# RWKV layer with a routed mixture of experts: block-by-block second GEMMs, a bank for the last half, other filler counts and dropped rows on three engines

## The diff under test

`second` takes feature block f outermost and waits for each block's activation by itself. `cv` is split into `cva` (blocks 0 and 1) and `cv` (2 and 3), and its last post uses the bank `ps_vr` in place of `ps_cv`. The filler groups `keep` go from 9 to 16 (four matmuls each, as before), 7 of them behind the last `oh` and 9 ahead of it; `WARM` goes from 7 to 5. Dropped rows of chunks 0 to 3 are scaled on GpSimd, 4 and 5 on ScalarE, 6 and 7 on VectorE (before: 0 to 5 on ScalarE, 6 and 7 on VectorE). The stage lists of all engines are in another order.

```diff
-DROP_ON_DVE = 2
+DROP_ON = "PPPPAADD"
-KEEP = [4, 4, 4, 4, 4, 4, 4, 4, 4]
-WARM = 7
+KEEP = [4] * 16
+WARM = 5
 ORDER = dict(
...
-    x3:6 cv:8 lg:6 oh:6 keep:0 x3:7 lg:7 x3:8 keep:1 lg:8 keep:2 oh:7 oh:8 keep:3 keep:4 keep:5 keep:6
-    keep:7 keep:8""",
+    x3:6 cva:8 cv:8 lg:6 keep:0 keep:1 x3:7 oh:6 keep:2 keep:3 x3:8 lg:7 keep:4 lg:8 oh:7 keep:5 keep:6 keep:7
+    keep:8 oh:8 keep:9 keep:10 keep:11 keep:12 keep:13 keep:14 keep:15""",
...
+        def mix_bank(q):
+            return ps_vr if q == NQ - 1 else ps_cv
...
+            for c in range(NCH):
+                if DROP_ON[c] != "P":
+                    continue
+                pool.wait_ge(s("dsc"), 1)
+                for q in runs[c]:
+                    pool.wait_ge(scat[q], 16 * qn[q])
+                for k in range(t0[c], t0[c] + nt[c]):
+                    last = g.tensor_scalar(rows[:, k, 0:C], rows[:, k, 0:C], dsc[:, 2, k:k + 1], 0.0, ALU.mult, ALU.add)
+                last.then_inc(drop_by["P"], 1)
...
+            def mixed_out(q, lo, hi):
+                c, j0, n = POST[q]
+                for j in range(n):
+                    for f in range(lo, hi):
+                        last = t_.matmul(mix_bank(q)[:, j * C:(j + 1) * C], kk[c % 2][:, f, (j0 + j) * TILE:(j0 + j + 1) * TILE],
+                                         wcv_sb[:, f, :], start=(f == 0 and j == 0), stop=(f == FB - 1 and j == n - 1))
+                return last
+            def cva(q):
+                c = POST[q][0]
+                pe.wait_ge(s("kka"), FB // 2 * c + 1)
+                if q == NQ - 1:
+                    pe.wait_ge(s("thr"), NCH)
+                elif q >= 1:
+                    pe.wait_ge(s("p2"), q)
+                mixed_out(q, 0, FB // 2)
             def cv(q):
-                c, j0, n = POST[q]
+                c = POST[q][0]
                 pe.wait_ge(s("kka"), FB // 2 * (c + 1))
-                if q >= 1:
-                    pe.wait_ge(s("p2"), q)
-                for j in range(n):
-                    for f in range(FB):
-                        last = t_.matmul(ps_cv[:, j * C:(j + 1) * C], kk[c % 2][:, f, (j0 + j) * TILE:(j0 + j + 1) * TILE],
-                                         wcv_sb[:, f, :], start=(f == 0), stop=(f == FB - 1))
-                last.then_inc(s("cvmm"), 1)
+                mixed_out(q, FB // 2, FB).then_inc(s("cvmm"), 1)
...
             def second(e):
                 p = e % 2
-                pe.wait_ge(s("e_g"), FB * (e + 1))
...
-                    for j in range(n):
-                        for f in range(FB):
+                    for f in range(FB):
+                        pe.wait_ge(s("e_g"), FB * e + f + 1)
+                        for j in range(n):
                             t = slice((j0 + j) * TILE, (j0 + j + 1) * TILE)
                             last = t_.matmul(e_bank(u)[:, j * C:(j + 1) * C], kk[p][:, f, t],
-                                             w2_sb[:, e, f, :], start=(f == 0), stop=(f == FB - 1))
+                                             w2_sb[:, e, f, :], start=(f == 0 and j == 0), stop=(f == FB - 1 and j == n - 1))
                     last.then_inc(s("e_y"), 1)
```

More of the change, by code:

```diff
@@ new lines @@
+    dve="""ln1:0 ln1m:0 n1:0 ln1:1 ln1m:1 ln1:2 ln1:3 ln1m:2 m1:0 m2:0 m3:0 ln1m:3 ln1:4 s:0 m1:1 m2:1 d1:0
+    ln1:5 d2:0 ln1m:4 m3:1 bv:0 aa:0 s:1 df:0 yq:0 m1:2 yy:0 d1:1 ry:0 m2:2 d2:1 ln1m:5 x1:0 m3:2 x1s:0
+    x1m:0 ln1:6 s:2 m1:3 bv:1 m2:3 aa:1 m3:3 df:1 d1:2 yq:1 xd:0 n1:1 d2:2 ck:0 x2d:0 yy:1 ry:1 s:3 bv:2
+    aa:2 x1:1 x1s:1 df:2 x2d:1 x1m:1 yq:2 ln1m:6 yy:2 d1:3 m1:4 ry:2 m2:4 d2:3 ln1:7 p2:0 x1:2 n1:2 m3:4
+    x1s:2 ck:1 n1:3 x1m:2 n1:4 s:4 ln1m:7 bv:3 zz:0 aa:3 df:3 m1:5 zs:0 m2:5 d1:4 x2d:2 yq:3 m3:5 yy:3
@@ new lines @@
+    zm:0 m1:6 ry:3 d2:4 ck:2 m2:6 x1:3 m3:6 x3:0 bv:4 x1s:3 x1m:3 aa:4 df:4 s:5 yq:4 yy:4 p2:1 ry:4 d1:5
+    s:6 zz:1 r0:0 zs:1 r1:0 x1:4 rc:0 zm:1 ri:0 x1s:4 oh:0 d2:5 x1m:4 m1:7 ck:3 m2:7 bv:5 x3:1 r2:0 m3:7
+    x2d:3 d1:6 r3:0 p2:2 d2:6 xd:1 aa:5 df:5 zz:2 yq:5 yy:5 zs:2 r0:1 xd:2 ry:5 zm:2 r1:1 rc:1 s:7 ri:1
+    xd:3 bv:6 x2d:4 x1:5 x3:2 ck:4 aa:6 oh:1 x1s:5 r4:0 x1m:5 p2:3 r2:1 df:6 xd:4 yq:6 zz:3 yy:6 d1:7
+    ry:6 zs:3 r3:1 d2:7 r0:2 x1:6 r1:2 rc:2 zm:3 n1:5 x1s:6 ck:5 x1m:6 ri:2 r4:1 oh:2 x3:3 bv:7 p2:4
@@ new lines @@
+    aa:7 r2:2 df:7 zz:4 yq:7 yy:7 zs:4 ry:7 zm:4 r3:2 r4:2 r0:3 xd:5 xd:6 x1:7 r1:3 x3:4 rc:3 ck:6 x1s:7
+    ri:3 p2:5 oh:3 x1m:7 zz:5 wl:0 r2:3 zs:5 r3:3 zm:5 r4:3 x3:5 r0:4 x2d:5 r1:4 rc:4 ri:4 x2d:6 oh:4
+    wl:1 r2:4 wl:2 r3:4 wl:3 r4:4 ck:7 wl:4 p2:6 r0:5 x2d:7 r1:5 rc:5 ri:5 oh:5 n1:6 zz:6 zs:6 zm:6 wl:5
+    r2:5 r3:5 r4:5 x3:6 wl:6 p2:7 xd:7 zz:7 wl:7 zs:7 n1:7 p2:8 zm:7 zz:8 r0:6 r1:6 zs:8 rc:6 zm:8 x3:7
+    ri:6 oh:6 r2:6 r3:6 r4:6 x3:8 r0:7 r1:7 rc:7 ri:7 oh:7 r0:8 r1:8 r2:7 rc:8 ri:8 r3:7 oh:8 r4:7 r2:8
@@ new lines @@
+    r3:8 r4:8""",
+    pe="""ln1m:0 hot:0 kmm:0 vmm:0 ln1m:1 hot:1 kmm:1 rmm:0 hot:2 ln1m:2 vmm:1 hot:3 kmm:2 rmm:1 hot:4 hot:5
+    ln1m:3 ry:0 hot:6 vmm:2 kmm:3 rmm:2 hot:7 x1m:0 vmm:3 ln1m:4 cr:0 ck:0 ry:1 kk1:0 kmm:4 rmm:3 cva:0 cv:0
+    ry:2 x1m:1 vmm:4 ln1m:5 cr:1 rmm:4 kmm:5 ln1m:6 ck:1 vmm:5 x1m:2 kmm:6 kk1:1 cr:2 ry:3 ck:2 ln1m:7
+    rmm:5 x3:0 cva:1 cv:1 lg:0 kk1:2 kmm:7 x1m:3 ry:4 vmm:6 cva:2 cv:2 oh:0 ck:3 cr:3 x3:1 kk1:3 rmm:6 lg:1 x1m:4
+    vmm:7 ry:5 cva:3 cv:3 x3:2 ck:4 oh:1 kk1:4 cr:4 rmm:7 lg:2 x1m:5 ry:6 cva:4 cv:4 ck:5 oh:2 x3:3 kk1:5 cr:5 lg:3
@@ new lines @@
+    ry:7 x1m:6 cva:5 cv:5 x3:4 ck:6 oh:3 kk1:6 cr:6 lg:4 x3:5 x1m:7 oh:4 cva:6 cv:6 lg:5 ck:7 oh:5 kk1:7 cr:7 cva:7 cv:7
+    x3:6 cva:8 cv:8 lg:6 keep:0 keep:1 x3:7 oh:6 keep:2 keep:3 x3:8 lg:7 keep:4 lg:8 oh:7 keep:5 keep:6 keep:7
+    keep:8 oh:8 keep:9 keep:10 keep:11 keep:12 keep:13 keep:14 keep:15""",
+    act="""ln1m:0 ln1m:1 m3:0 vmm:0 s:0 rmm:0 d2:0 m3:1 ln1m:2 vmm:1 s:1 x3a:0 rmm:1 d2:1 ln1m:3 m3:2 vmm:2 s:2
+    rmm:2 x1m:0 m3:3 ln1m:4 d2:2 x2a:0 x2a:1 vmm:3 kk1:0 kk2:0 s:3 rmm:3 cr:0 d2:3 x1m:1 m3:4 vmm:4
@@ new lines @@
+    ln1m:5 cr:1 s:4 x3a:1 rmm:4 ln1m:6 x2a:2 kk1:1 x1m:2 vmm:5 m3:5 kk2:1 d2:4 kk1:2 m3:6 x3:0 cr:2
+    x3a:2 ln1m:7 rmm:5 s:5 x2a:3 kk2:2 s:6 x1m:3 d2:5 r1:0 x2a:4 vmm:6 kk1:3 m3:7 x3:1 cr:3 kk2:3 rmm:6
+    d2:6 x1m:4 s:7 vmm:7 r1:1 x3:2 kk1:4 kk2:4 cr:4 x2a:5 x1m:5 d2:7 r1:2 rmm:7 kk1:5 x3:3 kk2:5 cr:5
+    x2a:6 x3a:3 x1m:6 wh:0 x3:4 r1:3 kk1:6 kk2:6 cr:6 x2a:7 wh:1 wh:2 r1:4 wh:3 x1m:7 x3:5 wh:4 wh:5
+    wh:6 wh:7 r1:5 x3a:4 kk1:7 kk2:7 cr:7 x3a:5 x3:6 x3a:6 r1:6 x3a:7 x3:7 x3:8 x3a:8 r1:7 r1:8""",
@@ L96, in rwkv_moe_kernel @@
+    pool="""ln1m:0 ln1m:1 ln1m:2 ln1m:3 ln1m:4 xx:0 x1m:0 ln1m:5 x1m:1 ln1m:6 x1m:2 xx:1 ln1m:7 zm:0 xx:2 xx:3
+    xx:4 x1m:3 xx:5 zm:1 x1m:4 zm:2 x1m:5 r4:0 xx:6 zm:3 x1m:6 r4:1 zm:4 r4:2 x1m:7 zm:5 r4:3 xx:7 r4:4
+    zm:6 r4:5 zm:7 zm:8 r4:6 r4:7 r4:8""")
 def rwkv_moe_kernel(nc, x, vecs, w_mix, w_ck, w_cv, wg, w1, w2, b2, out):
@@ L259, in rwkv_moe_kernel @@
             abin abexp th v_sb thr bv ascan df q y ry ryT x1 ln2_st ln2_mv x2nT h2T cx ck hmm relu crmm
-            thc cvmm p2 zz ln3_st ln3_mv drop x3T_mm x3T lgmm r0 r1 rexp rsum rgate rcand ridx oh rankmm
+            thc cvmm p2 zz ln3_st ln3_mv x3T_mm x3T lgmm r0 r1 rexp rsum rgate rcand ridx oh rankmm
             ohs rloc8 rloc rslot rsub sidx e_T e_x e_xlo e_w1hi e_w1lo e_h e_g e_y e_yb e_z e_st e_mv e_norm
-            e_tid newton dropv e_rstv e_sd e_rb efneg abneg""".split()
+            e_tid newton e_rstv e_sd e_rb efneg abneg""".split()
         for n_ in names:
@@ L271, in rwkv_moe_kernel @@
         x3_by = {e: sem(f"x3{e}") for e in sorted(set(X3_ON))}
+        drop_by = {e: sem(f"drop{e}") for e in sorted(set(DROP_ON))}
         scat = [sem(f"scat{q}") for q in range(NQ)]
@@ L325, in xx_done, with drop_done @@
             return xx_by[XX_ON[c]], XX_ON[:c + 1].count(XX_ON[c])
+        def drop_done(c):
+            return drop_by[DROP_ON[c]], DROP_ON[:c + 1].count(DROP_ON[c])
         def x2n_done(c):
@@ L371, in _ @@
             for c in range(NCH):
[L372 to L375, removed]
+                sp.wait_ge(*drop_done(c))
                 t = slice(t0[c], t0[c] + nt[c])
@@ L679, in drop_rows @@
                     last = a.activation(rows[:, k, 0:C], rows[:, k, 0:C], ACT.Copy, scale=dsc[:, 2, k:k + 1])
-                last.then_inc(s("drop"), 1)
-            for c in range(NCH - DROP_ON_DVE):
-                drop_rows(c)
+                last.then_inc(drop_by["A"], 1)
+            for c in range(NCH):
+                if DROP_ON[c] == "A":
+                    drop_rows(c)
             def x_hi(e):
@@ L976, in p2 @@
                 dve.wait_ge(s("thc"), c + 1)
-                v.scalar_tensor_tensor(z[q % 2][:, 0:n * C], thc[c % 2][:, t], 1.0, ps_cv[:, 0:n * C],
+                v.scalar_tensor_tensor(z[q % 2][:, 0:n * C], thc[c % 2][:, t], 1.0, mix_bank(q)[:, 0:n * C],
                                        ALU.add, ALU.mult).then_inc(s("p2"), 1)
@@ L1146, in _ @@
             drop_scale()
-            for c in range(NCH - DROP_ON_DVE, NCH):
+            for c in range(NCH):
```

(6 more changed lines are left out.)

## The program it belongs to

```python
# x: (2, 2048, 128).  Layer 1: RWKV time mixing and channel mixing
h  = layer_norm(x);  k, v, r = xk @ w_tk, xv @ w_tv, sigmoid(xr @ w_tr)
x1 = x + r * wkv(time_decay, time_first, k, v)          # a scan over time
h2 = layer_norm(x1)
kk = square(relu(ck @ w_ck))                            # 128 -> 512
x2 = x1 + sigmoid(cr @ w_cr) * (kk @ w_cv)              # 512 -> 128
x  = layernorm(x + x2)
# Layer 2: eight experts, each token to its best one, 512 tokens at most per expert
idx = argmax(softmax(x @ wg)); rank = cumsum(one_hot(idx)) - 1   # in token order
h   = gelu(dispatched @ w1[e] + b1[e])                  # 128 -> 512
y   = gate * (h @ w2[e] + b2[e])                        # 512 -> 128, 0 for dropped tokens
out = layernorm(x + y)
```

## The kernel as it stood

| | us |
|---|---|
| median of 3 runs | 256.48 (253.59 to 258.11) |
| the profiled execution, its own time | 257.06 |
| its span in the profile | 255.3 |
| TensorE busy in the span | 226.3 (89%) |
| VectorE busy | 199.1 (78%) |
| ScalarE busy | 173.5 (68%) |
| GpSimd busy | 154.4 (60%) |
| mean granted TensorE clock, share of full speed | 0.952 |

### One profiled run, no edit

How to read it: one execution, slowest core, us unless ns; L and a number is a source line. 1 busy time by engine, 2 the same in 40 slices (tenths; PEclk the granted TensorE clock), 3 DMA queues, 4 the chain that set the end, 5 groups by cost and what they waited for, 6 DMA issues and landing times. The chain is left out here.

```text
span 255.3 us, 4450 instructions
## 1 busy us (share of the span) xinstructions
PE 226.3 (89%) x1351; PEld 173.8 (68%) x1351; DVE 199.1 (78%) x708; ACT 173.5 (68%) x303; POOL 154.4 (60%) x206
## 2 busy tenths in 40 slices
PE   5989999999999899999989998789999999998400
PEld 5838547486459666868685867778499999987400
DVE  3889999999999999999996898464217776778710
ACT  2169998999979998999778963127455577558200
POOL 4399589889962051774877887653001675776670
PEclk9999999999999999999999999759999999999855
DMA  6970000000000000010199611003980010110110
GB/s 197 310 284 3 1 0 0 4 1 0 0 0 3 0 0 4 10 33 3 40 328 334 167 43 33 14 19 95 325 266 4 20 48 29 38 35 28 37 51 6
DMA packets 20455, 17.94 MB, mean 70 GB/s; under 512 B 2290, under 2 KB 16135, under 8 KB 20432
## 3 DMA queue, kind: packets, MB, share of 16 engines
q1 hardware_dynamic: 18240, 13.97, 18.4%
q0 software_dynamic: 2048, 3.67, 4.4%
q10 hardware_dynamic: 144, 0.02, 0.1%
HBM read 9.76 MB, written 8.45 MB: 71 GB/s over the span
## 5 line engine op out<-in xcount | busy, mean ns | idle before, releaser
L481 POOL DMA_INDIRECT disp<-rows,sidx x32 | 35.1, 1097 | 12.7 <-issue 8.8
L411 POOL TENSOR_SCALAR lnw<-mv 128x4 f32<-128x4 f32 (+1 forms) x29 | 11.2, 387 | 47.1 <-DVE mv L738 46.0
L412 POOL TENSOR_TENSOR rs<-lnw,mhalf 128x4 f32<-128x4 f32 (+1 forms) x29 | 33.5, 1154 | 2.4
L1251 PE MATMUL ps_cv<-wcv_sb,kk 128*128 128x128 f32 x256 | 30.4, 276 | 0.3 <-DVE z L977 0.2
L1227 PE MATMUL ps_h<-cx,wck_sb 128*128 128x512 f32 x64 | 30.5, 600 | 0.2 <-DVE cx L932 0.2
L1251 PEld LDWEIGHTS ps_cv<-wcv_sb,kk 128*128 128x128 f32 x256 | 29.4, 192 | 1.3 <-issue 0.9
L502 POOL DMA_INDIRECT out_dram<-xn,tid x20 | 19.8, 990 | 8.4 <-issue 4.8
L707 ACT ACTIVATE kk<-ps_h,vcol 128x512 f32<-128x512 f32 x16 | 11.0, 688 | 20.2 <-PE ps_h L1345 20.1
L639 ACT ACTIVATE kk<-ps_h 128x512 f32<-128x512 f32 x32 | 17.7, 589 | 2.7 <-PE ps_h L1227 2.7
L430 POOL TENSOR_SCALAR xn<-x_raw,rs,nmr 128x128 f32<-128x128 f32 x28 | 18.1, 658 | 0.8
L642 ACT ACTIVATE kk<-kk 128x1024 f32<-128x1024 f32 x16 | 16.9, 1058 | 0.5
(11 more groups left out here) (198 smaller groups left out, 639.0 us busy)
## 6 DMA issues: line engine op xcount, KB each, us to landing
disp<-fill SPq DMA_DIRECT2D x8, 260.0 KB, 4.8
x_raw<-disp SPq DMA_DIRECT2D x8, 260.0 KB, 4.3
x_raw<-in_x_dram SPq DMA_DIRECT2D x8, 256.0 KB, 5.1
w_sb<-in_w_dram SPq DMA_DIRECT2D x8, 256.0 KB, 6.5
out_dram<-rows SPq DMA_DIRECT2D x8, 256.0 KB, 5.6
EF<-in_w_dram SPq DMA_DIRECT2D x4, 256.0 KB, 3.9
AB<-in_w_dram SPq DMA_DIRECT2D x4, 256.0 KB, 6.0
disp<-rows,sidx POOLq DMA_INDIRECT x32, 2.5
```

Source lines behind the costliest of these rows:

```text
L412: last = g.tensor_tensor(dst, w, mhalf[:, 0:w.shape[1]], ALU.pow)
L481: g.indirect_dma_start(out=disp[:, :], out_offset=bass.IndirectOffsetOnAxis(ap=sidx[q % 2][:, j:j + 1], axis=0), in_=rows[:, qt[q] + j, :] ...
L1251: last = t_.matmul(ps_cv[:, j * C:(j + 1) * C], kk[c % 2][:, f, (j0 + j) * TILE:(j0 + j + 1) * TILE], wcv_sb[:, f, :], start=(f == 0), sto ...
```

## On the chip

New time over old: 1.0066, so slower.

| | before | after |
|---|---|---|
| median of 20 runs, us | 256.62 (252.63 to 261.16) | 256.22 (255.50 to 258.44) |
| ratio of the fastest runs | | 1.0066 [1.0039, 1.0093] |
| the profiled execution, its own time | 257.06 | 257.49 |
| its span | 255.3 | 255.7 |

Either way the change gained nothing; what it did is narrow the spread.

What follows compares the result with a forecast made beforehand. The prediction took VectorE, busy 78.94 of 80 us between 20 and 100 us, to bound the long first stage. Its terms, -0.7 -1.8 +1.1 -0.5 = -1.9 us, gave 254.6 us, range 250.0 to 259.0.

Steps and rivals of the forecast that it cites:

- The step that failed: Long first stage: bound by VectorE, no arithmetic moved off it, so its length stays within a microsecond.
- Warm matmuls: Before the expert stage: four warm instructions fewer on TensorE give back 1.8 us.
- Eight more fillers behind the last rank: Before the expert stage: eight more TensorE fillers cost 1.1 us at 0.14 us each.
- The 48 further fillers ahead of it: Between the stages, ahead of the last rank: 6.8 us, offset by 2.1 us idle, clock and unqueued ranks; even.
- the strongest way to the slower side: Between the stages: clock falls despite fillers, 56 more at 0.24 us, ending at 266 us; slower by over 2% given 0.07.
- A misread row: Start of expert stage: rows issued at 176.09 us all landed by 179.89 us, so fillers, not data, set the start.
- Per-block waits of the experts: Expert stage, second GEMM: waits are only 2.5 us in three places; counted as 0.5 us gained.
- The free bank and the split of the last post: End of first stage: last half of second GEMM skips waiting for the fourth feature block, gets a free bank; -0.7 us.
- Dropped rows off the path: ScalarE: relieving it of most dropped rows is off the path, with no term in the sum.

## Review

### Why the prediction was wrong

The prediction was 254.6 us, from 256.5 us, range 250.0 to 259.0. 256.22 us was measured, inside the range but with no gain: the medians lie 0.4 us apart, and the ratio of the fastest runs says 0.7% slower. The main cause of the missing gain is the new order of the engines' stage lists. With the old lists put back and all else as changed the kernel took 253.40 us, and its longest run (255.25 us) was shorter than the shortest of the changed kernel (255.50 us).

- **The step that failed: that the long first stage would keep its length within a microsecond, since the new order moves no arithmetic off VectorE.** VectorE's last read of the mixing layer's second GEMM came at 162.13 us instead of 158.15 us, +3.98 us, and with the old lists put back at 156.88 us. The amount of work on VectorE did not change; what changed is what it waits for. The forecast took an engine that is busy for 78.94 us of the 80 us between 20 and 100 us as a bound that order can't move. It is as busy there after the change (78.84 us), but the stage goes on to 158 us, and from 100 to 160 us VectorE was busy for 55.3 us before and 51.0 us after. The order of the lists does move it.
- **The place of one scatter accounts for 1.7 us of it.** GpSimd's list now has the first scatter of rows behind the normalisation of chunk 5. GpSimd was idle for 4.79 us and busy when it was needed: a small multiply of 3.60 us delayed the rows that ScalarE normalises and TensorE transposes, and four scatter issues from 116.43 to 121.47 us held up the statistics of post 3 (of nine, q = 3). With that scatter alone moved back (on GpSimd, and its index on VectorE), the multiply took 0.28 us, that post's rows came at 121.25 us instead of 123.03 us and the last read at 160.43 us. A single set of transposes that TensorE now does later is not enough by itself: moved back, VectorE's waits of 1.50 us for TensorE and 0.63 us for GpSimd became one of 1.69 us for GpSimd, and its next scan started at 125.24 us where it had started at 125.26 us.
- **The clock took about 1.6 us of the profiled loss, and the new order invites it.** The profiled execution of the changed kernel has a granted clock of 0.83 from 140 to 150 us, and the seventh post's 32 matmuls took 4.50 us; in the variant with the transposes moved, TensorE had the same idle gaps there, the clock stayed at 1.00, they took 3.82 us, and the last read was 1.6 us earlier, after reads that had been level up to 136.8 us. So chance of the execution plays a part. But of the six profiles with the new lists five have a clock below 1.00 somewhere from 125 to 150 us (0.68 to 0.89 over a stretch of 10 or 15 us), and neither of the two with the old lists has; TensorE is busy for 9.23 and 9.85 of the 10 us from 140 us with the old lists, 8.27 us as changed.
- **The rest stays open.** To the last read under the old lists, 5.25 us earlier, the scatter and the clock leave some 2 us (5.25 - 1.7 - 1.6, an estimate, as the parts need not add). Which other entries make it up was not tried. One place to look is VectorE's wait of 2.39 us for GpSimd at 143.23 us: it is 1.36 us in the kernel before and was 2.40 us with the scatter moved back.
- **Warm matmuls, forecast -1.8 us: right**, 4.46 instead of 6.17 us.
- **Eight more fillers behind the last rank, forecast +1.1 us: the block took 0.65 us less.** 56 took 6.50 us where 48 had taken 7.15 us, because all ran at full clock (0.12 us each), while part of the 48 of before ran at the low clock. The price of 0.14 us was also too high: it came from a group of eight, whose span has the end of its last matmul in it; between that group and the 56 it is (6.50 - 1.14) / 48 = 0.11 us each. So the eight cost 0.9 us, and the clock gave back 1.5 us.
- **The 48 further fillers ahead of it, taken as even: the way from the last read to that last block became 0.87 us shorter.** The clock of 160 to 170 us went from 0.63 to 1.00. The fillers and the new lists share this: with the old fillers in the changed kernel the way took 11.74 us (10.47 as changed), with the new fillers and the old lists 11.68 us (11.34 before). With the old fillers the clock was 0.88 and 0.61 from 160 to 180 us again, the way from the last read to the experts' transposes took 24.52 instead of 21.10 us, and the kernel took 260.21 us. The Trainium skill says in "TensorE: Matmul & The Clock Gate", section "What's actually happening", that the array runs at 2.4 GHz when busy and 1.2 GHz when idle; the two prices of a filler group of eight, 1.14 and 1.92 us, and the granted clock of 0.50 over 163 to 170 us in the kernel before agree with two such levels. So the strongest way to the slower side, a clock that falls in spite of the fillers (266 us), did not happen between the stages.
- **A misread row: the expert rows had not all landed at 179.89 us.** The 3.80 us from 176.09 us are the time in which the queue issued the eight loads; each landed 2.6 to 5.4 us after its own issue, the last issue being at 179.3 us:

```profile
L370 SPq DMA_DIRECT2D x_raw<-disp x8: 326/432/588, 176.1 to 179.3; - x8
...
DMA to landing us min/median/max: 2.6/4.3/5.4
```

  The conclusion drawn from it still holds, since the first transposes need the first load only: it had landed by 181.5 us at the latest, and they started at 182.49 us, behind the fillers.
- **Per-block waits of the experts, forecast -0.5 us: -0.31 us.** The 0.78 us wait at the last expert went, and came back, with the 0.31 us, when the second GEMMs waited for all their blocks again. The end hangs on the stores, which gained less than the wait.
- **The free bank and the split of the last post, forecast -0.7 us:** the gain is there only under the old lists. From the seventh post's read to the last one it took 10.35 us with the old lists, the split and the bank, 10.99 us before and 11.07 us as changed.
- **Dropped rows off the path: right.** With chunks 0 to 5 on ScalarE again the kernel took 255.98 us, against 256.22 us.

Summed by stage (the first, between the stages, the experts): forecast -0.7, -0.7 and -0.5 us; measured +3.98, -3.24 and -0.31 us. Two errors of opposite sign hid each other, and the total stayed within the range for the wrong reason.

### What to carry to other kernels

When a change reorders the stage lists of engines that run in a fixed order, compare the lists of every engine, also of one that is 60% busy. A long item moved out of a lull and in front of a short one that the critical engine waits for costs time though no work is added: here 5 us of scatter issues stood ahead of 1.4 us of statistics, and it cost 1.7 us. A row that shows an engine full speaks for its own stretch only.

Fillers that keep the matrix engine's clock up can be cheaper than none: a long run of them at full clock costs 0.12 us each, while at the low clock they cost up to twice that, and so does real work (the same four transposes took 1.06 us at 145.43 us of the changed kernel and 0.60 us at 144.97 us of the variant whose clock stayed up).

And when a change bundles parts, time them apart: here fillers that shortened their stretch by 2 to 3.4 us were shipped together with an order that cost 2.8 us in the median. Compare runs of one mean clock too, where they are listed: a run of the kernel before with 0.973 took 252.48 us, and none of the changed kernel, up to 0.976, took less than 255.50 us.

### What the runs showed of the hardware

- A GpSimd multiply of 128x4 elements, 0.20 us in the median of fifteen, took 3.60 us at 112.65 us in the changed kernel. Over that time VectorE ran seven operations of 0.69 us back to back that each read two operands from SBUF, beginning at 111.89 us:

```profile
111.89 0.68 DVE L892 TENSOR_TENSOR Y<-Ax,V 128x512 f32<-128x512 f32 x1
112.49 0.69 DVE L933 TENSOR_TENSOR x_raw<-x_raw,x 128x512 f32<-128x512 f32 x1
...
115.50 0.69 DVE L914 SCALAR_TENSOR_TENSOR Y<-THR,Y 128x512 f32<-128x512 f32 x1
116.10 0.67 DVE L749 BATCH_NORM_STATS2 st<-z 128x6 f32<-128x128 f32 x3
```

  It ended at 116.25 us, 0.15 us after VectorE had gone on to statistics, which read one. In the kernel before the same multiply took 1.81 us and ended at 115.80 us, again 0.15 us after VectorE's statistics began. The Trainium skill's "SBUF — State Buffer", section "Who interferes with whom", says: "A DVE instruction with two SBUF inputs contends with a GpSimd instruction that reads SBUF"; both cases agree with it. But such a run does not always keep GpSimd out. With the scatter moved back the same seven operations ran from 111.85 us, and in the midst of them the multiply took 0.28 us at 114.71 us (the three small operations ahead of it took 0.79, 0.56 and 1.37 us, where they had taken 0.19, 0.19 and 1.01 us):

```profile
114.26 0.68 DVE L907 SCALAR_TENSOR_TENSOR Y<-Y,V 128x512 f32<-128x512 f32 x1
114.86 0.68 DVE L856 TENSOR_TENSOR LS<-LS,G 128x512 f32<-128x512 f32 x1
```

  What decides between 3.60 and 0.28 us stays open.
- The granted clock is not settled by the order alone. Between 141.8 and 144.5 us TensorE did 1.03 us of work in the changed kernel and 1.05 us in the variant with the transposes moved; the clock was 0.83 over 140 to 150 us in one and 1.00 in the other. The executions' times go with it in part: in the changed kernel the five with a mean clock of 0.976 took 255.50 to 255.60 us, the one with 0.959 took 258.44 us.
- GpSimd's indirect DMA issues take 0.97 us each with 0.30 us between them, scatters and stores alike; two took 2.03 and 1.91 us, at 125.39 and 127.72 us of the changed kernel. Thirty-two scatters are 35.0 us of GpSimd, its largest item.
